# Another order of the pieces of a turn on four engines of a software-pipelined four-layer kernel

## The diff under test

No arithmetic changes. The four `turn` lists are put in another order, which changes when each piece runs relative to the others of its engine. On TensorE, the transposes for stage b (`b_xT`) go ahead of `c_av`, `a_kv` goes behind the query transposes (which then need their own wait for GpSimd's rope sum, the one new line), `b_up` goes behind `a_aT`, `c_xT` behind `a_out`, and the down projections stand one or two places later. On VectorE the convolution's taps 1 to 3 go ahead of `a_kv` and of the adapter's softmax, `b_res` behind `a_mix`. On ScalarE the first tap goes ahead of the gate's copy, `c_norm` ahead of `b_exp`; on GpSimd the gate product goes ahead of the norms of stage b. The splitting of the late weights (`split_late`, once, in turn 1) moves later in its turn.

```diff
--- before.py
+++ after.py
@@ -419,6 +419,7 @@
 
             def a_qT_(n):
                 pe.wait_ge(a_g.sem, a_g.at(n))
+                pe.wait_ge(g_qk.sem, g_qk.at(n))
                 transpose_tiles(A0, lambda t: qk[:, t, 0:P], ident).then_inc(p_qT.sem, 1)
 
             def a_num_(n):
@@ -563,45 +564,45 @@
                 a, b, c, d, e = live(i), live(i - 1), live(i - 2), live(i - 3), live(i - 4)
                 if a: a_xT_(i, odd, load)
                 if d: d_hidden(i - 3, 1 - odd, 0)
+                if e: d_yT(i - 4)
+                if c: c_scores(i - 2)
                 if d: d_cT(i - 3)
-                if c: c_scores(i - 2)
-                if e: d_yT(i - 4)
                 if a: a_vT_(i)
                 if d: d_hidden(i - 3, 1 - odd, 1)
                 if c: c_pT(i - 2)
                 if a: a_qk(i)
+                if b: b_xT(i - 1)
                 if c: c_av(i - 2)
-                if b: b_xT(i - 1)
                 if a: a_g_(i)
+                if b: b_small(i - 1)
                 if d: d_down(i - 3, 0)
-                if b: b_small(i - 1)
+                if d: d_hidden(i - 3, 1 - odd, 2)
                 if a: a_v_(i)
-                if d: d_hidden(i - 3, 1 - odd, 2)
-                if a: a_kv(i)
                 if a: a_qT_(i)
                 if d: d_hidden(i - 3, 1 - odd, 3)
                 if d: d_down(i - 3, 1)
+                if a: a_kv(i)
                 if d: d_hidden(i - 3, 1 - odd, 4)
                 if a: a_num_(i)
+                if c: r_xT(i - 2, odd)
                 if d: d_down(i - 3, 2)
-                if c: r_xT(i - 2, odd)
-                if d: d_down(i - 3, 3)
                 if d: d_hidden(i - 3, 1 - odd, 5)
                 if c: r_gate(i - 2)
+                if d: d_down(i - 3, 3)
                 if b: b_dnT(i - 1)
+                if d: d_hidden(i - 3, 1 - odd, 6)
+                if a: a_aT(i)
+                if b: b_up(i - 1)
                 if d: d_down(i - 3, 4)
-                if b: b_up(i - 1)
-                if d: d_hidden(i - 3, 1 - odd, 6)
+                if d: d_hidden(i - 3, 1 - odd, 7)
                 if d: d_down(i - 3, 5)
-                if a: a_aT(i)
-                if d: d_hidden(i - 3, 1 - odd, 7)
+                if a: a_out(i)
+                if d: d_hidden(i - 3, 1 - odd, 8)
                 if d: d_down(i - 3, 6)
-                if d: d_hidden(i - 3, 1 - odd, 8)
+                if d: d_down(i - 3, 7)
                 if b: c_xT(i - 1)
-                if a: a_out(i)
-                if d: d_down(i - 3, 7)
+                if d: d_down(i - 3, 8)
                 if b: c_project(i - 1)
-                if d: d_down(i - 3, 8)
                 if b: c_value(i - 1)
 
             for i in range(LEAD):
@@ -745,22 +746,22 @@
                 a, b, c, d, e = live(i), live(i - 1), live(i - 2), live(i - 3), live(i - 4)
                 if d: d_silu(i - 3, 0)
                 if a: x0_hi(i)
-                if second(i): split_late()
                 if c: c_exp(i - 2)
                 if a: a_vT_(i)
                 if c: c_pT(i - 2)
+                if b: copy_xT(i - 1, 1, B0)
                 if d: d_silu(i - 3, 1)
-                if b: copy_xT(i - 1, 1, B0)
+                if a: a_tap0(i)
+                if a: a_g_(i)
                 if b: b_small(i - 1)
-                if a: a_g_(i)
+                if d: d_silu(i - 3, 2)
                 if a: a_v_(i)
-                if a: a_tap0(i)
-                if d: d_silu(i - 3, 2)
+                if d: d_silu(i - 3, 3)
                 if a: a_qT_(i)
-                if d: d_silu(i - 3, 3)
-                if b: b_exp(i - 1)
                 if c: c_norm(i - 2, odd)
                 if d: d_silu(i - 3, 4)
+                if b: b_exp(i - 1)
+                if second(i): split_late()
                 if c: r_hi(i - 2, odd)
                 if d: d_silu(i - 3, 5)
                 if c: r_exp(i - 2)
@@ -768,8 +769,8 @@
                 if d: d_silu(i - 3, 6)
                 if e: e_norm(i - 4)
                 if d: d_silu(i - 3, 7)
+                if d: d_silu(i - 3, 8)
                 if b: b_layer_norm(i - 1)
-                if d: d_silu(i - 3, 8)
                 if b: copy_xT(i - 1, 2, B0)
                 if b: c_qkv(i - 1)
                 if d: d_y(i - 3)
@@ -1087,46 +1088,46 @@
                 a, b, c, d, e = live(i), live(i - 1), live(i - 2), live(i - 3), live(i - 4)
                 if d: d_gu(i - 3, 0)
                 if c: c_max(i - 2)
+                if b: a_layer_norm(i - 1)
                 if d: d_hid(i - 3, 0)
-                if b: a_layer_norm(i - 1)
                 if e: d_res(i - 4, odd)
                 if a: a_rope(i)
                 if c: c_res(i - 2)
                 if d: d_gu(i - 3, 1)
+                if d: d_hid(i - 3, 1)
+                if a: conv_tap(i, 1)
+                if d: d_gu(i - 3, 2)
                 if b: b_norm(i - 1, 0)
-                if d: d_hid(i - 3, 1)
-                if d: d_gu(i - 3, 2)
-                if b: b_norm(i - 1, 1)
+                if a: conv_tap(i, 2)
                 if d: d_hid(i - 3, 2)
                 if d: d_gu(i - 3, 3)
-                if b: b_logits(i - 1)
+                if b: b_norm(i - 1, 1)
+                if a: conv_tap(i, 3)
                 if a: a_kv(i)
                 if d: d_hid(i - 3, 3)
+                if d: d_gu(i - 3, 4)
+                if b: b_logits(i - 1)
                 if b: b_first(i - 1)
                 if b: b_weigh(i - 1)
-                if a: conv_tap(i, 1)
-                if d: d_gu(i - 3, 4)
-                if a: conv_tap(i, 2)
+                if a: a_den(i)
                 if d: d_hid(i - 3, 4)
-                if a: conv_tap(i, 3)
+                if d: d_gu(i - 3, 5)
+                if a: a_att(i)
+                if d: d_hid(i - 3, 5)
                 if a: conv_tap(i, 4)
-                if d: d_gu(i - 3, 5)
-                if a: a_den(i)
                 if c: r_groups(i - 2, 0)
-                if d: d_hid(i - 3, 5)
-                if b: b_res(i - 1)
-                if a: a_att(i)
+                if a: a_mix(i)
                 if c: r_groups(i - 2, 1)
                 if d: d_gu(i - 3, 6)
+                if b: b_res(i - 1)
+                if d: d_hid(i - 3, 6)
                 if c: r_groups(i - 2, 2)
-                if d: d_hid(i - 3, 6)
-                if a: a_mix(i)
-                if second(i): split_late()
+                if d: d_gu(i - 3, 7)
                 if c: r_groups(i - 2, 3)
-                if d: d_gu(i - 3, 7)
                 if d: d_hid(i - 3, 7)
                 if c: r_groups(i - 2, 4)
                 if d: d_gu(i - 3, 8)
+                if second(i): split_late()
                 if a: a_res(i, odd)
                 if c: r_combine(i - 2)
                 if b: c_value(i - 1)
@@ -1206,10 +1207,10 @@
                 if a: a_rope(i)
                 if c: ln_of(2, i - 2)
                 if b: b_norm(i - 1)
+                if e: ln_of(3, i - 4)
+                if a: a_gate(i)
+                if b: ln_of(1, i - 1)
                 if c: x3_lo(i - 2, odd)
-                if e: ln_of(3, i - 4)
-                if b: ln_of(1, i - 1)
-                if a: a_gate(i)
                 if a: ln_of(0, i)
 
             for i in range(LEAD):
```

## The computation

```
x = layernorm(x + gated_linear_attention(x))   # a: rope on q, k; 8 heads of 16; 5-tap depthwise conv of v; gate; Wo
x = layernorm(x + base(x) + low_rank(x))       # b: softmax router of 4 adapters of rank 1, 2, 4, 8; top 1
x = layernorm(x + causal_attention(x))         # c: one head of 128
x = layernorm(x + moe(x))                      # r, d: 16 experts of 64, 4 groups, top 2 groups, top 4; shared expert of 128
```

## Where the time went without the edit

| | before |
|---|---|
| median of 3 runs (lowest, highest) | 724.75 us (723.85, 725.23) |
| the profiled execution: its span | 722.4 us |
| TensorE matmul busy | 659.3 us, 91% |
| VectorE busy | 587.1 us, 81% |
| ScalarE busy | 486.4 us, 67% |
| GpSimd busy | 309.0 us, 43% |
| chain that ended last, by engine | PE 68%, DVE 14%, ACT 7%, issue 6%, POOL 3% |

### Profiler output for the unedited kernel

One profiled execution on the slowest core, in us unless ns is written; L12 is line 12 of the kernel. 1 busy time (PEld: TensorE's weight loads), 2 busy tenths in 40 slices (PEclk: granted clock), 3 DMA queues, 4 the chain that ended last, 5 costly groups with the idle time before them and its releaser, 6 DMA issues.

```text
span 722.4 us, 13085 instructions
## 1 busy us (share of the span) xinstructions
PE 659.3 (91%) x3654; PEld 508.6 (70%) x3654; DVE 587.1 (81%) x1873; ACT 486.4 (67%) x978; POOL 309.0 (43%) x793
## 2 busy tenths in 40 slices
PE   3466679999999999999999999999999999999994
PEld 2354557787878777777878787777868787767652
DVE  1566778989898898889898898889897998877672
ACT  2243548587786878686877877686877868676623
POOL 1234443445453535536454535436454535340311
PEclk9787979999999999999999999999999999999997
DMA  6000000000000010101000000101000000000001
GB/s 226 12 4 15 1 16 0 16 1 16 15 15 15 1 30 2 31 0 29 0 15 16 5 25 0 30 0 29 0 21 9 15 0 0 15 1 15 16 0 30
DMA packets 18678, 12.51 MB, mean 17 GB/s; under 512 B 704, under 2 KB 18240, under 8 KB 18368
## 3 DMA queue, kind: packets, MB, share of 16 engines
q1 hardware_dynamic: 18624, 11.95, 5.5%
HBM read 7.75 MB, written 4.19 MB: 17 GB/s over the span
## 4 chain that ended last, share of the span: by engine, by line
PE 68%; DVE 14%; ACT 7%; issue 6%; POOL 3%; DMA 1%; DVEq 0%; ACTq 0%; SPq 0%; POOLq 0%
PE bank L556 13%; PE bank L351 8%; PE bank L353 8%; PE bank L352 8%; PE bank L360 8%; PE bank L439 2%; PE bank L466 2%; PE bank L411 2%; PE bank L454 2%; DVE conv L954 2%; DVE gu L1067 1%; PE bank L477 1%; PE bank L510 1%; PE bank L478 1%; PE bank L523 1%
## 5 line engine op out<-in xcount | busy, mean ns | idle before, releaser
L556 PE MATMUL bank<-hid,whole 128*128 128x512 f32 x288 | 147.2, 593 | 0.8 <-DVE hid L1070 0.8
L351 PE MATMUL bank<-x3T_hi,w_hi 128*128 128x512 f32 x288 | 138.2, 480 | 1.8 <-DVE gu L1067 1.4
L738 ACT ACTIVATE silu<-bank 128x512 f32<-128x512 f32 x144 | 86.4, 600 | 65.0 <-PE bank L353 61.9
L1067 DVE TENSOR_TENSOR gu<-silu,bank 128x512 f32<-128x512 f32 x128 | 86.7, 677 | 41.1 <-ACT silu L738 18.5
L353 PE MATMUL bank<-x3T_hi,w_lo 128*128 128x512 f32 x288 | 113.5, 394 | 0.0
L352 PE MATMUL bank<-x3T_lo,w_hi 128*128 128x512 f32 x288 | 112.7, 391 | 0.0
L1171 POOL TENSOR_TENSOR moment<-stats 128x4 f32<-128x4 f32 x192 | 44.8, 266 | 150.1 <-DVE stats L881 134.3
L1077 DVE TENSOR_TENSOR hid<-gu,bank 128x512 f32<-128x512 f32 x128 | 87.2, 681 | 1.8 <-PE bank L556 0.8
L351 PEld LDWEIGHTS bank<-x3T_hi,w_hi 128*128 128x128 f32 x288 | 54.2, 188 | 31.0 <-ACT silu L738 9.9
L1157 POOL TENSOR_TENSOR qk<-rope_c,rope_s 128x512 f32<-128x512 f32 x32 | 40.6, 1280 | 82.6 <-DVE rope_s L843 82.6
L1171 POOL TENSOR_TENSOR rstd<-moment,whole 128x4 f32<-128x4 f32 x64 | 64.7, 1011 | 5.0
(11 more groups left out here) (196 smaller groups left out, 1635.7 us busy)
## 6 DMA issues: line engine op xcount, KB each, us to landing
x_in<-x SPq DMA_DIRECT2D x16, 256.0 KB, 2.9
out<-x SPq DMA_DIRECT2D x16, 256.0 KB, 2.3
whole<-w_whole SPq DMA_DIRECT2D x1, 1198.5 KB, 5.7
w_raw<-w SPq DMA_DIRECT2D x1, 1152.0 KB
w_raw<-w SPq DMA_DIRECT2D x1, 546.0 KB, 7.0
whole<-w_whole SPq DMA_DIRECT2D x16, 32.0 KB
whole<-w_whole SPq DMA_DIRECT2D x1, 64.0 KB
```

What stands on the lines that cost most here:

```text
L351: mm(out, wh, mh, start=True, stop=False)
L556: mm(YB[:], whole[:, a:a + P], hid[:, c % 2], start=c == 0, stop=c == CHUNKS).then_inc(p_w2.sem, 1)
L738: fn(silu[:, c % 2], GB[:], ACT.Silu).then_inc(a_silu.sem, 1)
L1067: tt(gu[:, c % 2], silu[:, c % 2], UB[:], ALU.mult).then_inc(v_gu.sem, 1)
```

## Forecast, written ahead of the run

TensorE was taken to bound the full turns, chains across engines the filling turns, with the emptying turns unchanged. 724.75 - 2.5 (wait of `c_av`) - 3 (fill) = 719.25 us; predicted 719.3 us, 8 times in 10 between 714 and 727 us.

## Measured

The edit cost 0.61% of the run time.

| | before | changed |
|---|---|---|
| median (lowest, highest), 7 runs each | 725.23 us (723.85, 726.53) | 730.16 us (727.99, 732.22) |
| ratio to before, 95% interval | | 1.0061 (1.0043 to 1.0079) |
| the profiled execution: its span | 722.4 us | 726.5 us |

The changed kernel is slower by 0.6%: 4.9 us by the medians, about 4.4 us by the ratio, which is taken over all runs. The forecast was 719.3 us.

A forecast was written before the change was run, and what follows sets the result against it.

The forecast's parts named there:

- the fill: Turns that fill the pipeline, bound by chains across engines: taps' saving against later stage b, a net gain of 3 us.
- the early taps: Taps 1 to 3 moved into VectorE's earlier idle time: up to 2.3 us off the attention-output chain in each of three turns.
- The late norm: In the fill, `b_up`, `b_res` and stage b's norm behind the mixing: input of `c_xT` about 1.5 us later in turn 1.
- The wait of `c_av`: Full turns: four `b_xT` transposes ahead of `c_av` hide up to 3.1 of 4.2 us waiting for ScalarE's copy; 2.5 counted.
- The other side: Full turns: VectorE waits in a new place, holding TensorE 0.7 us in each of 13: 728.3 us; slower by over 0.2%: 0.23.

## Review

### Why the prediction was wrong

**The main cause, and the step that failed: the fill.** For the three turns in which the pipeline fills, the prediction let the early taps save up to 2.3 us a turn, set the late stage b against that with about 1.5 us in turn 1, and counted a net gain of 3 us. It put no term for TensorE's clock into the sum, though the granted clock in 40 to 80 us was 0.84 in its own rows, so it could fall further. Measured, the kernel took 730.16 us where 719.3 was forecast, and in the traces the fill lost 4.7 us: turn 0 gained 1.96 us, and turns 1 and 2 lost 6.65. In these two turns the transposes (`c_xT`) that need the normed rows of stage b waited 10.4 us instead of 6.8, the granted clock was 0.65 and 0.78 instead of 0.73 and 0.86, and the same matmuls took 5.05 us more of TensorE's time.

That the clock is the larger part was tested with otherwise useless matmuls of constants in TensorE's waits of turns 0 to 2. They held the clock at 0.98 to 1.00 in 40 to 120 us of both orders: 19 matmuls in the old order, 31 in the new one. The kernel in the old order then took 718.85 us and in the new order 719.15 us, with ratios of 0.9925 (0.9908 to 0.9941) and 0.9937 (0.9913 to 0.9960) to the kernel before. So of the 4.4 us between the orders about 0.9 were left by the ratios, and that is no longer told from nothing. With the clock held up, each order gained: 6 us in the old one and 11 us in the new one by the medians. In the traces, turns 1 and 2 of the new order are 6.65 us longer than before, and 2.94 us longer with the clock held up in both; the other 3.7 us, at least, are the clock's. How the clock came to fall earlier is shown only in part: TensorE's waits together grew by 1.6 us in turn 1 and not at all in turn 2, where only the longest became longer.

The page "TensorE: Matmul & The Clock Gate" of the Trainium skill says, in its part on the HAM clock gate, that the slow clock is the default and that activity releases it. The runs agree: more matmuls, none of them needed, made both kernels faster.

**The late norm: 1.5 us was forecast for turn 1.** The direction was right and the size too small. With the clock held up, turn 1 lost 2.94 us. Counted from the turn's start, the norm of stage b began 0.92 us later, as its input now stands behind the attention's transposes and mixing. The norm itself took 1.74 us longer: it had moved into the time in which VectorE splits the late weights (`w_lo`), and its first three operations on GpSimd, on 128x4 elements, took 2.48 us instead of 0.52. About 0.3 us are the extra matmuls, which were still running when the normed rows were ready. "SBUF — State Buffer" of the Trainium skill says under "Who interferes with whom" that a VectorE instruction with two SBUF inputs contends with a GpSimd instruction that reads SBUF. The trace agrees: `w_lo` has two such inputs, and it began 0.16 us before the operations that stretched. No run moved the splitting alone, so this reason is read from the traces and not tested.

With the four pieces of stage b put back in the fill alone, turn 1 fell from 38.00 to 35.76 us, but turn 2 stayed at 38.87 against 38.99: the clock had fallen to 0.50 there before the pieces that were put back. The kernel took 727.79 us. Those four moves alone, made in the kernel before, cost 1.4% (734.59 us). So the late norm is a true cost, but only with the clock that it loses does it explain the result.

**The early taps: up to 2.3 us a turn was forecast.** Right in kind: TensorE's wait for the attention output went from 6.3 us to 2.1. Turn 0, which has nothing of stage b, ended 1.96 us earlier, but only about half of that is the order's: the attention was transposed 1.08 us earlier, and the rest is clock, as the output matmuls behind it took 1.19 us instead of 2.08. With the clock held up in both orders turn 0 took 19.00 us instead of 19.82. In turn 1 the attention was transposed 19.8 us after the start instead of 22.0. The end of that turn hangs on stage b, whose up projection `b_up` now stands behind these transposes, so the earlier attention could only lessen the delay.

**The wait of `c_av` (probabilities times values in stage c): a gain of 2.5 us was forecast from putting four transposes in front of it.** The wait went as forecast, from 4.2 us to 0.6. The gain did not come: twelve full turns took 480.67 us against 480.94. Before, from turn 8 on, turns of 39.8 us alternated with turns of 40.5 to 40.7, and the wait stood in the longer ones. Now they take 40.0 and 40.1 to 40.2: the short ones grew by 0.2 us. Part of that is laid bare in stage c's projections `c_project` and `c_value`, 2.89 us start to start instead of 2.61, which now stand close behind the copies that they need; about 0.2 us are in the experts' matmuls, and other pieces shrank. A run that in the full turns put `c_project` ahead of the last down projection again, and `a_out` behind `c_xT`, brought 0.22 us of it back and cost more elsewhere, 734.41 us in all. Which pair of neighbours in the list makes the short full turns 0.2 us longer stays open. The prediction did see that TensorE was busy 79.5 us of 80 there; it should have counted on nothing from a list in which every other neighbour changes too.

**The other side.** The 728.3 us named for it came near the 730.16 measured by luck: it put a new wait of VectorE into the full turns, and those did not change.

### What to carry to other kernels

Where an engine list is reordered in a pipeline that is saturated when full, the difference is made in the turns that fill it, and there the chain that ends the turn must be followed for each stage: an earlier attention output did not pay while the norm of stage b came later. A wait of TensorE can cost more than its length: filling the waits with useless matmuls raised the clock in 40 to 80 us from 0.84 to 0.98 and saved 6 us. Read the clock of a stage beside its waits, and when two orders differ in it, compare them with matmuls in the waits, looking in the trace that these do not themselves hold up the work behind them. A piece on GpSimd is not priced by its row alone, but by what VectorE does at that time.

### What the hardware showed unexpectedly

Filling TensorE's waits in three turns with matmuls of constants made the kernel before 0.75% faster by the ratio (718.85 us; without them 725.05 by the median), though each of them takes the engine 0.86 us at the full clock.

The same instruction at the same place can meet either clock. In turn 0, which is the same in the changed kernel and in the run that only put stage b back, the key-value matmuls took 2.02 us in that run and 1.09 us in the changed kernel, first row and second:

```profile
23.13 2.02 PE L416 MATMUL bank<-v_one,qk 128*128 128x136 f32 x8
```

```profile
22.76 1.09 PE L411 MATMUL bank<-v_one,qk 128*128 128x136 f32 x8
```

That run was 1.3 us behind at the end of turn 0, by these matmuls and the transposes just ahead of them, which took 1.09 us instead of 0.63. The scatter is seen in the times too: 4.2 us between the lowest and the highest of the changed kernel, 2.7 us in the kernel before.

The stretching beside GpSimd goes both ways. In the old order, with matmuls in the waits, it was VectorE's second `w_lo` that took 2.29 us, while GpSimd's gate product ran; in the changed order the same instruction took 1.21 us. First two rows of the old order, then one of the changed order:

```profile
56.90 1.31 POOL L1175 TENSOR_TENSOR oT<-mixT,gT 128x512 f32<-128x512 f32 x1
57.01 2.29 DVE L833 TENSOR_TENSOR w_lo<-w_raw,w_hi 128x1024 fp32r<-128x1024 f32 x1
```

```profile
54.82 1.21 DVE L835 TENSOR_TENSOR w_lo<-w_raw,w_hi 128x1024 fp32r<-128x1024 f32 x1
```
